# Softmax differences of a graph layer: three VectorE subtractions replaced by five accumulating matmuls

### What is the reference?

```python
def _L2_gnn_ref(x, edge_index, edge_attr, Wq, bq, Wk, bk, Wv, bv, We, be, Wskip, bskip, Wbeta, gamma, beta_bn):
    N, E, D, H, ED = (50000, 12500, 64, 8, 16)
    DH = D // H
    n, d = x.shape
    src, dst = (edge_index[0], edge_index[1])
    q = (x @ Wq + bq).reshape(n, H, DH)
    k = (x @ Wk + bk).reshape(n, H, DH)
    v = (x @ Wv + bv).reshape(n, H, DH)
    e = (edge_attr @ We + be).reshape(-1, H, DH)
    ke = k[src] + e
    ve = v[src] + e
    logits = (q[dst] * ke).sum(-1) / jnp.sqrt(jnp.float32(DH))
    m = jax.ops.segment_max(logits, dst, num_segments=n)
    p = jnp.exp(logits - m[dst])
    denom = jax.ops.segment_sum(p, dst, num_segments=n)
    alpha = p / (denom[dst] + 1e-16)
    out = jax.ops.segment_sum(alpha[:, :, None] * ve, dst, num_segments=n)
    out = out.reshape(n, d)
    x_r = x @ Wskip + bskip
    g = jax.nn.sigmoid(jnp.concatenate([out, x_r, out - x_r], axis=-1) @ Wbeta)
    out = g * x_r + (1.0 - g) * out
    mean = out.mean(axis=0)
    var = out.var(axis=0)
    out = (out - mean) * jax.lax.rsqrt(var + 1e-05) * gamma + beta_bn
    return jnp.where(out >= 0, out, 0.01 * out)

# reference(): four such layers, each followed by a residual and a layer norm
x = _layernorm(x + _L0_gnn_ref(x, ...))
x = _layernorm(x + _L1_gnn_ref(x, ...))
x = _layernorm(x + _L2_gnn_ref(x, edge_index, edge_attr_16, ...))
x = _layernorm(x + _L3_gnn_ref(x, edge_attr_64, src, dst, ...))
```

### What does the change do?

Three DVE operations of 40 x 500 (old maximum minus new, plus the mask, and logit minus new maximum) are taken out. In their place TensorE multiplies by the identity (`one`) and by a negated 40 x 40 identity (`less`, built once by GpSimd) and accumulates in PSUM: two matmuls after the logits are ready (logits into PB, mask into PA), three after the scan of the maxima. ACT then exponentiates from PSUM with two activations of 40 x 500 in place of one of 40 x 1000 in SBUF. The table `PACE` of this layer has new lags and lengths, and the next loads of a pair are released by the stage `dw` instead of `drn`.

```diff
--- before.py
+++ after.py
@@ -63,9 +63,9 @@
            (30, 7, 11, 1, 7, 32, 7, 7, 7, 7, 5, 7, 7, 7, 7, 14, 7, 9, 9, 5, 9, 12, 1, 7, 7, 7, 1, 5, 1, 7, 7,
                12, 1, 7, 7, 7, 12, 2, 7, 7, 9, 22, 7, 7, 7, 12, 7, 7, 15, 9, 7, 7, 5, 15, 7, 3, 7, 12, 2, 7, 7, 8,
                1, 7, 7, 52, 5, 5, 7, 10, 1, 20, 5, 9, 7, 7, 12, 22, 12, 9, 7, 15, 12, 5)),
-    "l2": ((0, 182, 273, 364),
-           (51, 1, 2, 37, 11, 1, 6, 6, 9, 1, 10, 44, 1, 1, 13, 6, 3, 4, 2, 3, 7, 7, 5, 39, 10, 1,
-            29, 1, 24, 4, 18, 6, 16, 2, 5, 2, 23, 3, 16, 2, 27, 5, 7, 12, 17, 18, 29, 1, 2, 1)),
+    "l2": ((0, 159, 274, 434),
+           (2, 6, 10, 31, 11, 1, 6, 5, 37, 9, 8, 32, 1, 2, 2, 2, 1, 2, 3, 31, 21, 1, 5, 25, 25, 30,
+            6, 5, 10, 5, 1, 1, 28, 20, 3, 22, 9, 3, 3, 6, 2, 5, 41, 3, 6, 45, 7, 15, 39)),
     "d3": ((0, 777, 1541, 2404),
            (74, 317, 183, 97, 241, 4, 209, 218, 213, 4, 240, 5, 347, 291, 809, 37)),
     "l3": ((0, 120, 240, 360),
@@ -149,6 +149,7 @@
         a_edge, a_cnt = mat(36), mat(36)
         w_q, w_k, w_v, w_skip, w_ek, w_ev = (mat(128) for _ in range(6))
         w_zo, w_zx = mat(128), mat(128)
+        less = mat(40)
         w_e1, w_e2, w_n, w_c, w_oc = (mat(128) for _ in range(5))
         assert used[0] <= 3072, used[0]
 
@@ -272,7 +273,7 @@
                    "dfac", "dsum", "dln", "drec", "fac", "bf0", "bf1", "sf0", "sf1", "bf2", "bf3", "sf2", "sf3",
                    *elu_steps[:-1], *ln_names(3), "res3", *ln_names(4), *out_steps)
         P2 = Phase("l2", *edges, "tT", "cat", "own", "dT", "dm", "ds", "hold0", "dq", "hold1", "q", "qb", "kv", "qk", "vc", "logit", "lg",
-                   "mc0", "mx0", "mc1", "mx1", "dr", "drn", "dw", "exp", "den0", "den1", "b", "wv", "s0", "s1",
+                   "mc0", "mx0", "mc1", "mx1", "dw", "expa", "exp", "den0", "den1", "b", "wv", "s0", "s1",
                    "dln", "drec", "bd", "o", "xr", "xrb", *gate_steps, "df", "gd", "u", "um", "us", "outT",
                    "rows", "rowsu", "uq")
         P3 = Phase("l3", *edges, "tT", "cat0", "cat1", "lin0", "lin1", "olin", "lrelu", "olrelu", *ln_names(1),
@@ -565,7 +566,7 @@
 
             for l in range(L):
                 sp.sem_inc(turned_out[l], 16 * 4)
-            run(P2, loads2, "drn", ("u", turned2), ("um", more2), ("rowsu", lambda i, l: store_rows(P2, T3, i, l, 2 * D)))
+            run(P2, loads2, "dw", ("u", turned2), ("um", more2), ("rowsu", lambda i, l: store_rows(P2, T3, i, l, 2 * D)))
 
 
             wait_phase_done(sp, P2)
@@ -652,6 +653,8 @@
                                      channel_multiplier=1))
 
             where_zero(B4[:, :], [[-1, H1], [-32, 2], [0, 64]])
+            step(g.affine_select(out=less[0:40, :], in_=less[0:40, :], compare_op=ALU.not_equal, fill=-1.0, base=0,
+                                 pattern=[[-1, 40]], channel_multiplier=1))
             where_zero(B8[:, :], [[-32, 2], [-1, 8], [0, 8]])
 
             step(g.memset(HSEL[:, :], 0.0))
@@ -1015,6 +1018,20 @@
                 yield from pe(P, i, l, "qb", kv)
                 yield from pe(P, i, l, "vc", lambda l: mm(PA[l][0:40, 0:W], HSEL[:, :], H[l][:, :]))
 
+                one, minus = IDN[0:40, 0:40], less[0:40, :]
+                if (yield P.place("lg")):
+                    after(P, i, l, "lg", True)
+                    mm(PB[l][0:40, 0:W], one, SQ[l][0:40, :], True, False)
+                    mm(PA[l][0:40, 0:W], one, MC[l][0:40, :], True, False)
+
+                def steps(l):
+                    mm(PB[l][0:40, 0:W], minus, MX[l][0:40, 1:W + 1], False, True)
+                    mm(PA[l][0:40, 0:W], minus, MX[l][0:40, 1:W + 1], False, False)
+                    return mm(PA[l][0:40, 0:W], one, MX[l][0:40, 0:W], False, True)
+                if (yield P.place("mx1")):
+                    after(P, i, l, "mx1", True)
+                    steps(l).then_inc(P.s[l], 1)
+
                 def weights(l):
                     mm(PA[l][:, 0:W], B8[0:40, :], RW[l][0:40, W:2 * W])
                     return mm(PB[l][:, 0:W], B8[0:40, :], RW[l][0:40, 0:W])
@@ -1171,7 +1188,8 @@
                 yield from each(P, i, l, "q", on(Y), on(PA), ACT.Identity, bias=v["bq"])
                 yield from each(P, i, l, "qk", on(WD), on(PA), ACT.Copy)
                 yield from each(P, i, l, "logit", on(SQ, 40), on(PA, 40), ACT.Copy, scale=float(H2) ** -0.5)
-                yield from each(P, i, l, "dw", lambda l: RW[l][0:40, :], lambda l: RW[l][0:40, :], ACT.Exp)
+                yield from each(P, i, l, "dw", lambda l: RW[l][0:40, W:2 * W], lambda l: PB[l][0:40, 0:W], ACT.Exp)
+                yield from each(P, i, l, "dw", lambda l: RW[l][0:40, 0:W], lambda l: PA[l][0:40, 0:W], ACT.Exp)
                 yield from each(P, i, l, "s1", on(SQ, 40), on(Y, 40), ACT.Ln, bias=v["tiny"][0:40, :])
                 yield from each(P, i, l, "dln", on(SQ, 40), on(SQ, 40), ACT.Exp, scale=-1.0)
                 yield from each(P, i, l, "xr", on(XS), on(PB), ACT.Identity, bias=v["bskip"])
@@ -1502,9 +1520,6 @@
                 yield from tt(P, i, l, "kv", on(H), on(PB), on(Y), ALU.mult)
                 yield from scans(P, i, l, "lg", ("mx0", "mx1"), "mx2", 2, on(MX, 128, 1), on(MC), on(SQ), R8, R8R, ALU.add,
                       ALU.max, before=lambda l: MX[l][:, 0:1])
-                yield from tt(P, i, l, "mx1", on(RW, n), on(MX, n), on(MX, n, 1), ALU.subtract)
-                yield from tt(P, i, l, "dr", on(RW, n), on(RW, n), on(MC, n), ALU.add)
-                yield from tt(P, i, l, "drn", on(RW, n, W), on(SQ, n), on(MX, n, 1), ALU.subtract)
                 yield from scans(P, i, l, "exp", ("den0", "den1"), "den2", 3, on(Y), on(RW), on(RW, 128, W), R8, R8R)
                 yield from tt(P, i, l, "b", on(WD), on(WD), on(PA), ALU.mult)
                 yield from scans(P, i, l, "wv", ("s0", "s1"), "s2", 5, lambda l: S[l][0], on(PB), on(WD), R64, R64)
```

### What does the profiler show before the change?

The page is one execution under the profiler, slowest core; times in us unless marked ns, Lnnn a source line. Parts: engine busy times, 40 slices in busy tenths (PEclk is TensorE's granted clock), DMA queues, the critical chain, the costliest instruction groups (busy, mean ns, idle before and its releaser), DMA issues.

```text
span 6900.6 us, 82809 instructions
## 1 busy us (share of the span) xinstructions
PE 5759.2 (83%) x14069; PEld 2356.0 (34%) x14069; DVE 5190.2 (75%) x7922; ACT 3583.4 (52%) x6256; POOL 4810.6 (70%) x3791
## 2 busy tenths in 40 slices
PE   4898998878967888888888887777777698878887
PEld 2444444434432222222222222333333244433333
DVE  3666666656758999999999995788888744458886
ACT  2888888875641222222222222344444387768886
POOL 4888888888878888888888810654444188877777
PEclk9999999989986677777777776777777799989999
DMA  2777777786542222222222211554544389975553
GB/s 62 188 185 187 184 189 187 186 145 118 118 92 44 50 47 49 49 49 48 49 50 48 49 26 25 135 131 131 136 127 129 87 212 215 217 171 113 111 120 71
DMA packets 983017, 780.86 MB, mean 113 GB/s; under 512 B 683389, under 2 KB 882567, under 8 KB 982844
## 3 DMA queue, kind: packets, MB, share of 16 engines
q1 hardware_dynamic: 791644, 611.76, 37.0%
q0 software_dynamic: 191200, 167.53, 12.5%
HBM read 417.82 MB, written 360.80 MB: 113 GB/s over the span
## 4 chain that ended last, share of the span: by engine, by line
PE 35%; DVE 25%; issue 15%; SPq 14%; ACT 7%; DMA 2%; DVEq 1%; POOL 1%; ACTq 0%; POOLq 0%
PE PA L841 21%; PE PB L841 12%; SPq L465 8%; DVE BIG L1338 5%; ACT SQ L1079 4%; DVE XD L1338 4%; SPq L450 3%; SPq L453 2%; DVE MX L1338 2%; DVE WD L1364 1%; DVE Y L1364 1%; DVE H L1364 1%; PE PA L926 1%; DMA UN<-MB 1%; DVE Y L1338 1%
## 5 line engine op out<-in xcount | busy, mean ns | idle before, releaser
L686 POOL DMA_INDIRECT TILE<-T,MAPV x800 | 1095.0, 1369 | 921.7 <-issue 527.4
L1079 ACT ACTIVATE SQ<-SQ 128x500 f32<-128x500 f32 (+2 forms) x1800 | 1091.8, 616 | 108.4 <-DVE SQ L1407 68.1
L1079 ACT ACTIVATE SQ<-PA,VEC 128x500 f32<-128x500 f32 x950 | 638.3, 672 | 705.5 <-PE PA L841 589.3
L841 PE MATMUL PA<-SQ,AVG 128*128 128x500 f32 x1200 | 693.1, 667 | 50.3 <-ACT SQ L1079 48.0
L702 POOL DMA_INDIRECT BIG<-T,MAPV x400 | 496.4, 1241 | 265.5 <-issue 265.5
L807 POOL DMA_INDIRECT out<-ROWS,SCATI x400 | 530.8, 1327 | 207.7 <-issue 119.7
L702 POOL DMA_INDIRECT BIG<-x,DSTI x400 | 506.3, 1266 | 188.3 <-issue 121.3
L702 POOL DMA_INDIRECT URING<-TU,DSTI x400 | 539.1, 1348 | 121.9 <-issue 119.2
L702 POOL DMA_INDIRECT MAPV<-MAP,SRCI x400 | 525.8, 1314 | 123.6 <-issue 121.3
L702 POOL DMA_INDIRECT BIG<-x,SRCI x400 | 506.0, 1265 | 121.9 <-issue 121.9
L733 POOL DMA_INDIRECT MAP<-MAPV,SCATI x400 | 504.2, 1261 | 122.0 <-issue 119.2
(11 more groups left out here) (279 smaller groups left out, 12012.4 us busy)
## 6 DMA issues: line engine op xcount, KB each, us to landing
T<-ROWS SPq DMA_DIRECT2D x150, 448.0 KB
MA<-MASKS SPq DMA_DIRECT2D x400, 125.0 KB
T<-ROWS SPq DMA_DIRECT2D x300, 112.0 KB
XD<-xT SPq DMA_DIRECT2D x200, 125.0 KB
XG<-BIG POOLq DMA_DIRECT2D x50, 500.0 KB
XN<-H SPq DMA_DIRECT2D x200, 125.0 KB
UN<-MB SPq DMA_DIRECT2D x200, 125.0 KB
MB<-MASKS SPq DMA_DIRECT2D x200, 125.0 KB
```

The lines of the kernel that those rows point to most:

```text
L686: g.indirect_dma_start(tile[l][0:TE, c:c + cols], None, table, bass.IndirectOffsetOnAxis(index(q * J2 + h * J + j), 0)).then_inc(P.got[l], 16)
L841: return t.matmul(o, a, b, start=start, stop=stop)
L1079: a.activation(o(l), in_(l), f, **kw).then_inc(P.s[l], 1)
```

### How fast was the old version?

| | before |
|---|---|
| median of 3 runs | 6899.73 us (6898.08 to 6905.36) |
| the profiled execution | 6902.53 us |
| its span in the trace | 6900.6 us |
| busy over the span: PE / DVE / ACT / POOL | 83% / 75% / 52% / 70% |
| mean granted TensorE clock | 0.846 |

### What was predicted before the run?

DVE (88.4 of 100 us busy) and PE (76.9) share the query layer's bound; PE's 15.5 + 3.0 = 18.5 us makes a pair about 21.3 us. Gain 50 x 1.3 = 65 us, so 6838 us, range 6770 to 6925.

### What happened to the run time?

The kernel now needs 1.5% more time.

The kernel with the change takes 7008.99 us (median of 3 runs, 6997.47 to 7010.02) against 6899.73 us: slower by a factor of 1.0151, 95% interval 1.0128 to 1.0174, or 109 us. About 100 us of it lie in the query layer, which now ends near 5610 us of the span in place of 5510.

A forecast was written before the change was run, and what follows sets the result against it.

The forecast's parts named there:

- DVE loses 2.0 us a pair and gets down to 18.0: Query layer: removing three DVE operations (670 + 668 + 668 ns) takes 2.0 us a pair off DVE's about 20.0.
- The five matmuls add 3.0 to 3.7 us a pair on TensorE: Query layer: five added matmuls of 500 columns, priced from rows of 598 and 748 ns, 3.0 to 3.7 us a pair.
- 15.5 us of old work: Query layer: PE's old 17.4 us a pair shrinks to 15.5 as its clock goes from 0.80 to 0.9.
- A fuller TensorE is granted a clock of about 0.9: Query layer: a fuller PE gets about 0.9 in place of 0.80, since the next stage has 1.00 at 90% busy.
- The fuller engine is busy 87 to 88% of the time: Query layer: fuller engine busy as DVE is now, so 18.5 us of PE work makes a pair about 21.3 us.
- The new order of issue wins or loses a little: Query layer: the new order of issue loses or wins a little beside the 65 us gain; no size given.
- The strongest way to the other side: Query layer: clock stays 0.80, PE needs 20.8 us, a pair 23.6, kernel near 6950 us; slower by over 0.2%: 0.25.

### Why was the prediction wrong?

The forecast was 6838 us, faster by about 60; the kernel takes 7009 us, slower by 109 (1.0151, interval 1.0128 to 1.0174). The main cause is the five 40 x 40 matmuls on TensorE: the changed kernel without them takes 6861 us, 148 us less. They take 7.3 us of TensorE a pair where 3.0 to 3.7 were allowed for, and make it the full engine, at 23.6 us of work in 25.2 us a pair. They cost so much for two reasons. Each leaves two records in the trace and was priced as one, and TensorE runs much of its work at the lower clock level: with the same five on 128 x 128 of the array, the same 500 columns and the same order, the query layer's clock is 0.96 in place of 0.76 and the kernel takes 6821 us. The narrow five don't have to lower the clock to cost time: the old kernel with the five added, and the next loads released later, takes 7025 us, 129 us more than the 6896 us measured beside it, at a clock of 0.82 in this layer against 0.78.

Point by point:

- *DVE loses 2.0 us a pair and gets down to 18.0.* Nearly right: DVE's busy time fell from 20.2 to 18.5 us a pair. But it was worth less than that even with nothing added on TensorE: without the five matmuls a pair takes 22.2 us, against 23.0 before.
- *The five matmuls add 3.0 to 3.7 us a pair on TensorE.* This term was mis-sized by half; it measured 7.3 us. The means of 598 and 748 ns that it was built from are those of one record, and a matmul of 500 columns of 4-byte values leaves two: the groups of before counted about 60 such records beside 31 pairs, which could have been read there. TensorE's whole work was forecast at 15.5 us of old work and 3.0 of new, 18.5 us a pair; it measured 16.3 and 7.3, 23.6 together, against 17.8 before. So 4.3 of the 5.1 us that the forecast missed lie in this term. About half of the 4.3 went with the clock: on 128 x 128, at 0.96, the five take 5.1 us.
- *A fuller TensorE is granted a clock of about 0.9, as in the next stage, where it is busy 90% at 1.00.* This step failed too. TensorE got fuller, 93.5%, and in the same 100 us in which the clock had been 0.80 it was 0.77 (0.78 and 0.76 over the layer). In 2 us steps it sits at half speed for 12 us on end with TensorE busy all the time; what ran ahead of the fall were transposes and matmuls on 40 rows or 40 columns. That the busy share alone doesn't decide is shown by the kernel with the five on 128 x 128: there TensorE is *less* busy (88%) and its clock is 0.96. The next stage has no matmul on 40 rows or columns, so it was no model for this one; in its groups of before, 5500 to 5800 us, TensorE has transposes and matmuls like this one alone:

```profile
L841 PE MATMUL PB<-SQ,AVG 128*128 128x500 f32 x210 | 110.0, 636 | 10.0 <-ACT SQ L1079 10.0
```

As far as the numbers go, it took both misses to turn the sign. The count alone wouldn't have made the kernel slower: the five on 128 x 128 are ten records a pair too, busy 32.3 + 31.5 + 31.0 + 31.0 + 30.0 = 155.8 us in 650, or 5.1 us a pair, and with them the kernel is faster than before by 1.2%. Nor, by an estimate, the clock alone: half of 7.3 us beside the 16.3 us of other work, at 93.5% busy, makes 21.3 us a pair. The kernel with these wide five comes near the forecast, with 18.9 us of TensorE and 21.4 us a pair where 18.5 and 21.3 stood, but out of other terms, 13.8 + 5.1 in place of 15.5 + 3.0: that is in part luck.
- *The fuller engine is busy 87 to 88% of the time.* It is busy 93.5% in this order; 23.6 us of work make 25.2 us a pair. In the old order it was 84 to 89%, with 28.2 us a pair.
- *The new order of issue wins or loses a little.* It wins 125 us: with the old lags and lengths the changed kernel takes 7134 us. ACT's wait for TensorE's sums and DVE's for ACT are longer there (74.6 and 75.8 us in 700, against 49.5 and 9.7), which fits, but no run shows that they are the reason.
- *The strongest way to the other side: the clock stays at 0.80, a pair takes 23.6 us, 6950 us.* This was the right mechanism, TensorE as the full engine. It was too weak, as it priced each of the five at half, and the clock went a little below 0.80.

At the upper level the narrow matmul is no cheaper than the wide one: with the five added to the old kernel the matmul of the mask took 579 ns a record on 40 x 40, and in the changed kernel on 128 x 128 it takes 582. The Trainium skill, "TensorE: Matmul & The Clock Gate", in "Why this matters for your kernels", says that a single matmul over 32 rows takes as long as one over 128; these two numbers, from 40 rows and 128, agree. The same page, in "Part 1: The HAM clock gate", gives the clock two levels, 1.2 and 2.4 GHz; the 2 us steps agree, with 0.50 or 1.00 wherever no change of level falls into the step.

What stays open: whether the rows, the columns or both of the 40 x 40 matter for the clock, whether the loads of the weights do, which widened along with the matmuls, and what part the transposes ahead of the fall have; no run varied them apart. Nor was the padding tried in the old order.

### What carries over to other kernels?

Count the records of a matmul against the times its stage runs before taking a mean as its price, and price it at both levels of the clock. Where small matmuls are added to TensorE, try them padded to the whole array: in this kernel the padding took 188 us off, more than leaving the matmuls out altogether (148 us). And don't carry a granted clock over from a stage whose matmuls have another shape, however alike the busy shares are.

### What was unexpected of the hardware?

The clock stayed at half speed from about 5011 to 5024 us with TensorE busy 2.00 of every 2.00 us. Added work made the rest of the layer faster: with the five wide matmuls the kernel takes 6821 us (0.9883 of before, 0.9866 to 0.9899), without any of them 6861 us (0.9947, 0.993 to 0.9964), at clocks of 0.96 and 0.81 in this layer. TensorE's other work is 13.8 us a pair with them and 16.7 without.
